# Nine full products for the convolution of the first and last tile, and three rows of tiles 4, 5 and 6 added by accumulating DMAs

**Trace summary.** The page is one execution under the profiler, slowest core; times in us unless marked ns, Lnnn a source line. Parts: engine busy times, 40 slices in busy tenths (PEclk is TensorE's granted clock), DMA queues, the critical chain, the costliest instruction groups (busy, mean ns, idle before and its releaser), DMA issues.

```text
span 271.8 us, 4786 instructions; the slowest of 8 cores (268.6 to 271.8 us)
## 1 busy us (share of the span) xinstructions
PE 226.3 (83%) x1695; PEld 206.9 (76%) x1695; DVE 177.3 (65%) x482; ACT 109.9 (40%) x307; POOL 93.6 (34%) x122
## 2 busy tenths in 40 slices
PE   0059859999799899299999974999999899999960
PEld 0026858899698787188989964989999789999950
DVE  0055992899995888889998789999783413413000
ACT  0025001103567520135554437445352655587750
POOL 0001970003689643510322177033115212133533
PEclk9999975999979999779999999999998599999995
DMA  3999999999797960059799029930000010000000
GB/s 76 220 315 281 355 309 315 333 238 302 186 345 260 262 235 12 0 151 274 268 244 306 1 64 226 248 104 0 1 2 0 0 23 0 2 0 2 0 21 10
DMA packets 15783, 40.70 MB, mean 150 GB/s; under 512 B 3056, under 2 KB 5136, under 8 KB 15760
## 3 DMA queue, kind: packets, MB, share of 16 engines
q1 hardware_dynamic: 12752, 37.69, 47.5%
q10 hardware_dynamic: 3008, 2.71, 4.0%
HBM read 39.86 MB, written 0.53 MB: 149 GB/s over the span
## 4 chain that ended last, share of the span: by engine, by line
PE 53%; DVE 17%; POOL 9%; DMA 6%; issue 5%; ACT 5%; ACTq 4%; POOLq 0%; DVEq 0%
PE bank L699 52%; DVE xb L1157 6%; DMA xb<-in_x 6%; POOL acc L685 3%; DVE xb L1175 3%; ACT hid L901 3%; POOL w_lo L665 2%; ACTq L930 2%; POOL cls_hid L661 2%; POOL rstd L608 2%; ACTq L557 2%; DVE xb L1186 1%; DVE prod L1266 1%; DVE terms L1203 1%; ACT scaled L901 1%
## 5 line engine op out<-in xcount | busy, mean ns | idle before, releaser
L901 ACT ACTIVATE hid<-bank,b1s 128x256 f32<-128x256 f32 (+2 forms) x160 | 57.1, 433 | 48.6 <-PE bank L699 46.2
L699 PE MATMUL bank<-w2s,hid 128*128 128x128 f32 x512 | 66.6, 279 | 1.0 <-ACT scaled L901 0.7
L699 PEld LDWEIGHTS bank<-w2s,hid 128*128 128x128 f32 x512 | 62.0, 194 | 2.1 <-issue 1.2
L685 POOL TENSOR_TENSOR acc<-acc,scaled 128x256 f32<-128x256 f32 (+1 forms) x40 | 29.7, 744 | 82.9 <-ACT scaled L901 81.9
L1157 DVE TENSOR_TENSOR xb<-xb 128x1024 f32<-128x1024 f32 x40 | 50.5, 1287 | 3.0 <-DMA xb<-in_x 2.9
L699 PE MATMUL bank<-spread_sb,terms 128*128 128x128 f32 (+5 forms) x180 | 30.0, 333 | 5.8 <-DVE terms L1203 5.7
L699 PEld LDWEIGHTS bank<-spread_sb,terms 128*128 128x128 f32 (+1 forms) x180 | 28.0, 235 | 7.6 <-DVE terms L1203 6.9
L699 PE MATMUL bank<-xn_hi,w_hi 128*128 128x256 f32 x96 | 31.4, 327 | 1.4 <-DVE xn_lo L1292 0.8
L1175 DVE TENSOR_TENSOR xb<-xb 128x384 f32<-128x384 f32 (+2 forms) x32 | 29.8, 930 | 0.7
L699 PE MATMUL bank<-xn_lo,w_hi 128*128 128x256 f32 x96 | 27.7, 288 | 0.0
L699 PE MATMUL bank<-xn_hi,w_lo 128*128 128x256 f32 x96 | 27.6, 288 | 0.0
(11 more groups left out here) (129 smaller groups left out, 315.1 us busy)
## 6 DMA issues: line engine op xcount, KB each, us to landing
xb<-in_x SPq DMA_DIRECT2D x48, 512.0 KB, 11.0
xb<-in_x SPq DMA_DIRECT2D x24, 256.0 KB, 9.8
xb<-in_x ACTq DMA_DIRECT2D x8, 256.0 KB, 14.7
w_stage<-in_w SPq DMA_DIRECT2D x8, 256.0 KB, 13.9
w2s<-in_w SPq DMA_DIRECT2D x8, 256.0 KB, 14.3
spread_sb<-in_spread SPq DMA_DIRECT2D x1, 736.0 KB, 15.6
out_dram<-ot ACTq DMA_DIRECT2D x6, 64.0 KB, 3.3
hid<-in_w_proj SPq DMA_DIRECT2D x1, 256.0 KB, 4.9
```

The source lines that it names most:

```text
L685: eng.tensor_tensor(acc[:, g % 2, 0:nt], acc[:, g % 2, 0:nt], scaled[:, k % 2, 0:nt, :], ALU.add)\
L699: return nc.tensor.matmul(o, lhsT, rhs, start=start, stop=stop)
L901: return nc.scalar.activation(o, i, f, **kw)
```

**Timings so far.**

| what | before |
|---|---|
| median of 3 runs | 276.94 us (276.16 to 277.38) |
| the profiled execution's own time | 273.81 us |
| its span on the slowest core | 271.8 us (cores 268.6 to 271.8) |
| TensorE busy | 226.3 us, 83% |
| VectorE busy | 177.3 us, 65% |
| ScalarE busy | 109.9 us, 40% |
| GpSimd busy | 93.6 us, 34% |
| mean granted TensorE clock, this core | 0.933 |
| chain that ended last, by engine | PE 53%, DVE 17%, POOL 9%, DMA 6% |

**Task.**

```python
def tok(x, conv_w, conv_b):            # x: (128, 64, 64, 128) float32
    y = conv2d_depthwise(x, conv_w, 3x3, padding 1) + conv_b
    y = sum_windows(y, 8x8, stride 8) / 64
    return y.reshape(B, 64, C)         # 64 tokens of 128 channels for each image

h = concat([cls_tok, tok(x)], axis=1)
h = h + mixer(layernorm(h))            # 3 long causal convolutions by FFT, gated
h = h + ffn(layernorm(h))              # 8 experts 128->512->128, gelu, top 2 of 8, layer norm
```

**Modification.** Tiles 4, 5 and 6 load only rows 1, 2, 3, 0 and 7 from the sync engine's queue. GpSimd then issues three DMAs for each that read rows 4, 5 and 6 and add them into rows 1, 2 and 3 where they lie. VectorE does two row additions there in place of five, and such a tile takes 5 places of the ring in place of 10. Tiles 0 and 7 are convolved in nine full products of 128 partitions and 128 columns, with matrices of their own. All matrices come as int8 in one load (336 KB in place of 736 KB), into space that the weights of expert 6 take later, and ScalarE casts them: those for tile 0 first, those for the pairs over them after its convolution. Those for tile 7 are loaded again in float32 after the convolution of tile 6. The scheduler's entries follow, so the order of stages on the engines is computed anew.

```diff
+SPREAD_HOME = NE - 2
-SUM_TILES = ()
+SUM_TILES = (4, 5, 6)
...
         if t == 0:
-            put("DMA", 3800, 0, "load_mixer")
+            put("DMA", 1000, 0, "load_spread")
+            put("DMA", 2000, 0, "load_mixer")
...
-            put("PE", 4100 if nt == 1 else 2500, w, "conv", t, 0,
-                [("terms", t, TERM_OPS - 1), old("pooled", g - 2), ("load_mixer", 0, 0)])
+            put("PE", 2100 if nt == 1 else 2500, w, "conv", t, 0,
+                [("terms", t, TERM_OPS - 1), old("pooled", g - 2),
+                 ("spread_cast", 0, 0 if t == 0 else 1), ("load_whole", 0, 0) if t == TILES - 1 else None])
...
+    both = (down, np.eye(NWIN), up)
+    whole = [np.einsum("pq,hjk->hpjqk", np.kron(np.eye(IMG), both[a]), both[b].reshape(2, HALF, NWIN)).reshape(P, P)
+             for a in range(3) for b in range(3)]
...
-        "spread": np.concatenate(spread, 1).astype(np.float32),
+        "spread": np.concatenate(whole + spread, 1).astype(np.int8),
+        "whole": np.concatenate(whole, 1).astype(np.float32),
...
             for e in range(NE):
+                if e == SPREAD_HOME:
+                    eng.wait_ge(S["spread_cast"], 2)
                 eng.dma_start(w1_stage[:, e, :], w1[:, e, :]).then_inc(w1_loaded[e], 16)
...
+            eng.wait_ge(S["conv_summed"], TILES - 1)
+            eng.dma_start(spread[:, 0:TERMS * P], whole_d).then_inc(S["spread_loaded"], 16)
...
-                if t == 0:
-                    eng.wait_ge(S["mixer_loaded"], MIXER_W)
+                if t < 2:
+                    eng.wait_ge(S["spread_cast"], t + 1)
+                if t == TILES - 1:
+                    eng.wait_ge(S["spread_loaded"], 32)
                 wait(eng, S["pooled_ready"], g - 1)
+                if plain(g):
+                    o = bank[CONV_BANK][:, g % 2 * N:g % 2 * N + P]
+                    for n in range(TERMS):
+                        last = mm(o, terms[:, n, :], spread[:, n * P:(n + 1) * P], n == 0, n == TERMS - 1)
+                    last.then_inc(S["conv_summed"], 1)
+                    return
...
+                if stage == "spread_cast":
+                    lo, n = ((0, TERMS * P), (TERMS * P, pair_cols))[k]
+                    eng.wait_ge(S["spread_loaded"], 16)
+                    wait(eng, S["conv_summed"], k)
+                    act(spread[:, 0:n], spread_8[:, lo:lo + n]).then_inc(S["spread_cast"], 1)
```

More of the change, by code:

```diff
@@ L185, in stage_graph @@
         if t == 0:
-            put("DMA", 3800, 0, "load_mixer")
+            put("DMA", 1000, 0, "load_spread")
+            put("DMA", 2000, 0, "load_mixer")
         if t == 2:
             for e in range(NE):
-                put("DMA", 1700, 0, "load_w", 0, e)
+                put("DMA", 1700, 0, "load_w", 0, e, [("spread_cast", 0, 1) if e == SPREAD_HOME else None])
+    put("DMA", 2500, 0, "load_whole", after=[("conv", TILES - 2, 0)])
     first = -20
@@ L205, in stage_graph @@
         put(engine, ns, first, stage, after=[(a, 0, 0) for a in after])
+    for n in range(2):
+        put("ACT", (1300, 1700)[n], (-11, 0)[n], "spread_cast", 0, n,
+            [("load_spread", 0, 0), ("conv", 0, 0) if n else None])
     for n in range(WARM):
@@ L387, in build @@
 def build(nc, x, cls_row, cls_col_d, conv_w, conv_b, w_proj, w_filt, w_gate, w1, b1, w2, b2_blocks,
-          ln_g, ln_b, out_g, out_b, ident_d, centre_d, dft_d, idft_d, pe_mats_d, iota_d, spread_d, out):
+          ln_g, ln_b, out_g, out_b, ident_d, centre_d, dft_d, idft_d, pe_mats_d, iota_d, spread_d, whole_d, out):
     ctx = ExitStack()
@@ L422, in build @@
         coef_all = sb("coef_all", [P, TERMS, CH])
-        spread = sb("spread_sb", [P, spread_d.shape[1]])
+        pair_cols = spread_d.shape[1] - TERMS * P
+        spread = sb("spread_sb", [P, pair_cols])
         terms = sb("terms", [P, TERMS, CH])
@@ L434, in build @@
         w1_stage = sb("w1_stage", [P, NE, HID])
+        spread_8 = w1_stage[:, SPREAD_HOME:NE, :].rearrange("p e n -> p (e n)").bitcast(mybir.dt.int8)\
+            [:, 0:spread_d.shape[1]]
         by_ch = sb("by_ch", [P, N])
@@ L512, in build @@
         CLS_FFN2_BANK = FFN2_BANK[0]
-        S = {n: sem(n) for n in """consts_loaded mixer_loaded out_w_loaded fills coef_steps
-            rows_added cols_added whole_added terms_ready half_summed conv_summed diag_ready coef_spread coef_ready
+        S = {n: sem(n) for n in """consts_loaded spread_loaded spread_cast mixer_loaded out_w_loaded fills coef_steps
+            rows_added cols_added whole_added terms_ready conv_summed diag_ready coef_spread coef_ready
             pooled_ready pooled_transposed h0_ready norm_steps projected proj_copied
@@ L546, in build @@
                  (ln_gc[:, :], ln_g), (ln_bc[:, :], ln_b)]
-        mixer_w = [(dft[:, :, :], dft_d.rearrange("p (a b) -> p a b", a=2)),
-                   (idft[:, :, :], idft_d.rearrange("p (a b) -> p a b", a=2)), (spread[:, :], spread_d),
+        mixer_w = [(spread_8, spread_d), (dft[:, :, :], dft_d.rearrange("p (a b) -> p a b", a=2)),
+                   (idft[:, :, :], idft_d.rearrange("p (a b) -> p a b", a=2)),
                    (b2s[:, :, :], b2_blocks), (b1s[:, :, :], b1)]
         out_w = [(out_gr[:, :], out_g.partition_broadcast(P)), (out_br[:, :], out_b.partition_broadcast(P))]
-        CONSTS, MIXER_W, OUT_W = 16 * len(consts + small), 16 * len(mixer_w), 16 * len(out_w)
+        CONSTS, MIXER_W, OUT_W = 16 * len(consts + small), 16 * (len(mixer_w) - 1), 16 * len(out_w)
         windows = x.rearrange("b (i r) (j m) c -> (b i) r j (m c)", r=POOL, m=POOL)
@@ L583, in _ @@
             load_tile(0)
-            for dst, src in mixer_w:
-                eng.dma_start(dst, src).then_inc(S["mixer_loaded"], 16)
+            for n, (dst, src) in enumerate(mixer_w):
+                eng.dma_start(dst, src).then_inc(S["mixer_loaded" if n else "spread_loaded"], 16)
             for t in (1, 2):
@@ L752, in convolve @@
                 eng.wait_ge(S["terms_ready"], TERM_OPS * (t + 1))
-                if t == 0:
-                    eng.wait_ge(S["mixer_loaded"], MIXER_W)
+                if t < 2:
+                    eng.wait_ge(S["spread_cast"], t + 1)
+                if t == TILES - 1:
+                    eng.wait_ge(S["spread_loaded"], 32)
                 wait(eng, S["pooled_ready"], g - 1)
-                o = bank[CONV_BANK][:, g % 2 * N:g % 2 * N + nt * P].rearrange("p (m j) -> p m j", j=NWIN)
[L757 to L777, removed]
@@ new lines, in convolve @@
+                if plain(g):
[4 more added lines that the diff above has]
+                    return
+                o = bank[CONV_BANK][:, g % 2 * N:g % 2 * N + nt * P].rearrange("p (m j) -> p m j", j=NWIN)
+                h, at = t - GROUP_START[g], 0
+                pieces = []
@@ new lines, in convolve @@
+                for a in range(3):
+                    for b, lo, width in COL_TERMS:
+                        size = NWIN if (a, b) == (1, 1) else width
+                        pieces.append((a, b, lo, width, size, at))
+                        at += BLOCKS * size
+                pieces.sort(key=lambda piece: piece[0:2] != (1, 1))
+                for a, b, lo, width, size, at in pieces:
+                    m = spread[:, at:at + BLOCKS * size].rearrange("p (m j) -> p m j", j=size)
+                    first = (a, b) == (1, 1) and h == 0
+                    j0 = h * HALF - lo
+                    j1 = j0 + (NWIN if first else width)
+                    j0, j1, cut = max(j0, 0), min(j1, NWIN), max(-j0, 0)
+                    last = mm(o[:, :, j0:j1], terms[:, 3 * a + b, :], m[:, :, cut:cut + j1 - j0], first,
+                              h == 1 and (a, b) == (2, 2))
```

**Effect.** The kernel now needs 5.2% less time.

| | before | after |
|---|---|---|
| median | 276.55 us (274.27 to 277.38, 4 runs) | 261.89 us (261.06 to 262.90, 4 runs) |
| span, slowest core | 271.8 us | 259.0 us |
| mean granted clock, median of each die | 0.938, 0.942 | 0.968, 0.970 |
| TensorE busy, slowest core | 226.3 us | 215.0 us |

The ratio is 0.9484, 95% interval 0.9416 to 0.9552: 14.7 us less. The forecast was 266 us, range 259.5 to 272.5.

The account below looks back on a forecast made before the run. TensorE was taken to bound the kernel at tiles 0 and 7, with its clock. Gains of 3 us at tile 0, 3.4 and 3 at tile 7, 3 in the middle, less 1, made about 11: 266 us, range 259.5 to 272.5.

Parts of the forecast that it names:

- full products are much faster: Convolutions of tiles 0 and 7: nine full products, 18 instructions, take about 2.4 us at full clock, 4.8 us at half.
- the clock would hold at tile 7: Last convolution: full products were expected to keep up the clock, which fell to 0.60 during the old one.
- the clock of the first convolution might stay low after the wait for `terms`: Tile 0: TensorE sat idle for 3.94 us first, so the low clock may stay; saving 3.1 to 5.5 us.
- tile 7 would give 6.4 us (3.4 for the products, 3 for the clock behind): Tile 7: 3.4 us, plus some 3 us from the 6.8 us at half clock between 211.2 and 218 us.
- later waits would swallow half of what tile 0 gives, leaving 3 us: Tile 0: of 3.1 to 5.5 us, waits for weights and VectorE may swallow half, say 3 us.
- only 3 us could come back in the middle, by nine row additions less on VectorE: Summed tiles: 11.6 us of VectorE spared, but TensorE already busy 16.18 of 20 us, so only about 3 us returns.
- the parts would add up: Whole kernel: gains at tile 0, tile 7 and the middle, less 1 us of costs, sum to about 11 us.
- The strongest way to the slower side, late transfers that hold VectorE and GpSimd: Tiles 4, 5, 6: VectorE waits some 4 us longer each, expert sums delayed; 280 us. Slower by over 0.5%: chance 0.06.
- About 1 us of cost on the path: Two casts on ScalarE, nine DMA issues on GpSimd and a late load, put at 1 us on the path.

**Why the prediction was right in size, and which steps missed.**

The kernel went from 276.55 to 261.89 us, where 266 us had been forecast. **The main cause is TensorE's busy time: over the eight cores its median fell from 225.7 to 214.6 us, 11.1 of the 14.5 us by which the median span fell; its idle time fell by 3.4 us.** Nearly all of the busy time is saved by the nine full products of tiles 0 and 7: with them alone, and no accumulating DMA, it was 216.5 us. They are 18 instructions in place of 36, and at tile 7 they don't bring the clock down. The full products alone made the kernel 6.8 us faster, the accumulating DMAs alone about 5 us (a single run), both together 14.7 us. Put on top of the other, the full products are worth 9.8 us and the DMAs 7.9 us.

The number came within its range, but the terms behind it missed to the same side: what the forecast had for the middle, and for tile 0, was too little.

- *That full products are much faster: right.* Forecast were 2.4 us at the full clock; the last convolution took 2.22 us on all cores (4.9 to 5.8 us before), the first 2.27 to 4.21 us (6.0 to 8.2 before).
- *That the clock would hold at tile 7: right; the reason, half of the array's rows, is shown only in part.* With the nine full products done twice there, 36 instructions like before, the clock stayed at 1.00 and they took 4.23 us. With the half-row products at the same place in the order it fell to 0.67 in the 4 us behind them, though TensorE had been busy but for 0.06 us. So neither the number of instructions in a row nor gaps explain the fall; their shape does. But 34 of those 36 instructions also stream only 64 or 80 columns in place of 128, and whether it is the rows, the columns or both stays open. The Trainium skill ("TensorE: Matmul & The Clock Gate", section "What's actually happening") says that a gate sets the clock by how busy TensorE has been recently. In this trace the profile's busy time did not tell what the clock would do; whether the array itself was less busy under the smaller products, no run here shows.
- *That the clock of the first convolution might stay low after the wait for `terms`: half right.* Two of eight cores kept it at 1.00, the others lost part of it.
- *That tile 7 would give 6.4 us (3.4 for the products, 3 for the clock behind): right.* With tile 7 alone back in halves the kernel took 267.6 us, 5.7 us more.
- *That later waits would swallow half of what tile 0 gives, leaving 3 us: missed.* With tile 0 alone back in halves the kernel took 268.7 us, 6.8 us more (up to 1.1 of them from a later start in that execution). The wait for that convolution also stops VectorE, 4.90 us in the trace before: its next instruction in its fixed order needs group 0's tokens, and the rows of tile 1 stand behind it. Faster products free both engines. The values of tiles 0 and 7 don't add up, though: with both in halves, as in the kernel before, and only the accumulating DMAs added, the kernel took 271.7 us (a single run), 9.8 us more and not 12.5. That is near the 9.4 us forecast for the two together, which is in part luck, as the split between them was off.
- *That only 3 us could come back in the middle, by nine row additions less on VectorE: the step that missed most.* The accumulating DMAs alone gave about 5 us; taken away from the kernel after, they cost 7.9 us (269.8 us). And the larger part comes another way than forecast. With the summed tiles kept at ten places of the ring each, the additions were spared just the same and the kernel took 269.4 us, as if nothing were gained. What they bring depends on five places less for a tile: loads fill the time from 102 to 116 us, in which the DMA share was 0.02 before and is 1.01 after, and tile 5's terms come at 138.5 us in place of 159.8. The forecast priced the spared instructions and not the loads that start earlier. What the additions bring by themselves stays open, since with ten places a late row also stopped GpSimd and, behind it, TensorE, which stood idle for 4.1 us from 130 to 145 us against 0.2 us in the kernel after.
- *That the parts would add up: no.* They give 6.8 and about 5 us singly and 14.7 together. With either half of the change alone the tokens of group 2 (tiles 3 and 4) are ready for the experts at 163.2 or 163.8 us, against 163.8 before; with both at 159.8. With only the full products TensorE stood idle for 4.94 us just ahead of that point, and its next convolution took 4.96 us in place of 2.63; with only the DMAs it hardly waited there (0.3 us), so there its own work was the limit. This fits that each half alone runs into what the other removes; no run was made to show it.
- *The strongest way to the slower side, late transfers that hold VectorE and GpSimd: it exists, but cost nothing that shows here.* After the change VectorE waits 5.7 us in all for rows before its additions, against 2.9 us before, and not 4 us more for each of three tiles. GpSimd waits up to 11.07 us for tile 5's row, and the next expert sums start right behind its DMAs, at 124.61 us; but TensorE was idle for only 0.2 us (median; 1.1 us on the slowest core) from 120 to 145 us, and the wait ends at 122.46 us, ahead of group 2's statistics at 131.31 us. With ten places a tile it waited until 138.57 us and held that group's normalization up by some 5 us.
- *About 1 us of cost on the path: in keeping with the trace, not measured by itself.* The first cast (1.19 us on ScalarE) ends at 28.5 us, well before its use. The second, 1.42 us, starts at 40.64 us and stands ahead of the copy of group 0's tokens at 41.97 us. The late load is not waited for. That accumulation needs GpSimd's queue is what the Trainium skill states ("DMA: Bandwidth & Descriptors", section "SWDGE vs HWDGE vs iDMA"); the trace agrees, with nine such issues on GpSimd at 0.9 us each.

**What to carry to other kernels.**

Where TensorE is the budget, look at products that fill half its rows or stream few columns: at the full clock each instruction of them took as long as a full one here (0.12 us), and they can take the clock down for the work behind them, so that fewer and fuller products may be cheaper even if half of what they multiply is zero. Price a change to a load by when the loads behind it can start, not only by the instructions that it spares. In a fixed order, ask what an engine's wait holds up behind it: here a convolution of some 7 us stopped two engines, and a DMA's issue on GpSimd can stop a normalization.

**What the runs showed of the hardware that was not expected.**

- TensorE, busy for at least 3.94 of every 4 us from 180 us on, fell to a granted clock of 0.67 (over 4 us) behind 36 instructions on 64 rows, 34 of them with 64 or 80 columns, and stayed at 1.00 behind 36 on 128 rows and 128 columns.
- Those 36 smaller instructions took 4.51 us at the full clock, and 36 full ones 4.23 us: half the rows and about half the columns saved no time. Eighteen full ones took 2.22 us.
- An accumulating DMA of 512 KB landed 8.5 us (median) after its issue, no more than the 12.6 us of the plain 512 KB loads in their fuller queue.
